# Layout of the projection tile of a recurrent layer: time innermost instead of gate column

### What does this kernel compute?

```python
x = x + _L0_cond_ref(x, cond_1024, ...)        # x1
xW = jnp.einsum('ntd,dg->ntg', x, Wx) + b      # the projection, 4 gates of 512
def step(carry, xw_t):
    prev_h, prev_c = carry
    a = xw_t + prev_h @ Wh
    i = jax.nn.sigmoid(a[:, :Hdim])
    f = jax.nn.sigmoid(a[:, Hdim:2 * Hdim])
    o = jax.nn.sigmoid(a[:, 2 * Hdim:3 * Hdim])
    g = jnp.tanh(a[:, 3 * Hdim:])
    next_c = f * prev_c + i * g
    next_h = o * jnp.tanh(next_c)
    return ((next_h, next_c), next_h)
```

### What does the change do?

The tile `xw` had, in each partition and half, 20 time slots of 64 gate columns; it now has 64 gate columns of 20 time slots. Its size is the same. The four slots that one sum adds were 64 values (256 bytes) apart and are now neighbours; columns were neighbours and are now 20 values (80 bytes) apart. The transpose and the projection's bias addition write into the new layout in the order they had, so that each value they write lies 80 bytes from the one before it, within a run of eight.

```diff
--- before.py
+++ after.py
@@ -135,10 +135,11 @@
         LEAD = GROUP // B
         SLOT_W = GATES * HG
-        xw = [sb(f"xw{i}", [P, 2, BT + LEAD, SLOT_W]) for i in range(2)]
-        stages = [xw[i][:].rearrange("p h t g -> p (h t g)")[:, 0:GATES * D] for i in range(2)]
+        xw = [sb(f"xw{i}", [P, 2, GATES * HC, B, BT + LEAD]) for i in range(2)]
+        stages = [xw[i][:].rearrange("p h k b t -> p (h k b t)")[:, 0:GATES * D] for i in range(2)]
@@ -701,7 +702,7 @@
                     else:
                         piece = int(unit[2:])
                         nh, g = divmod(piece, GATES)
-                        dst = xw[par][:, nh, LEAD:, g * HG:g * HG + HG].rearrange("p t (c b) -> p c t b", b=B)
+                        dst = xw[par][:, nh, g * HC:g * HC + HC, :, LEAD:].rearrange("p c b t -> p c t b")
                         src = ps_prep[piece % 2][:, 0:HC * TOK].rearrange("p (c t b) -> p c t b", c=HC, b=B)
                         bias = gate_bias[:, nh, g].unsqueeze(2).unsqueeze(3).broadcast_to([P, HC, BT, B])
                         last = tt(dst, src, bias, ALU.add)
@@ -710,14 +711,15 @@
 
             def turn_half(t, s, par, nh):
                 dve.wait_ge(rec_mm[nh], t + 1)
-                dst = xw[par][:, nh, s:s + LEAD].rearrange("p q (k b) -> p k q b", b=B)
+                dst = xw[par][:, nh, :, :, s:s + LEAD].rearrange("p k b q -> p k q b")
                 nc.vector.transpose(dst, ps_rec[nh][:, 0:GATES * HU]).then_inc(turn_done[nh], 1)
 
             def gate_inputs(t, s, par, nh):
 
                 dve.wait_ge(turn_done[nh], t + 1)
-                src = xw[par][:, nh, s + 1:s + 1 + LEAD].rearrange("p q g -> p g q")
-                nc.vector.tensor_reduce(inputs[nh], src, AX.X, ALU.add).then_inc(inputs_done[nh], 1)
+                src = xw[par][:, nh, :, :, s + 1:s + 1 + LEAD]
+                nc.vector.tensor_reduce(inputs[nh].rearrange("p (k b) -> p k b", b=B), src, AX.X,
+                                        ALU.add).then_inc(inputs_done[nh], 1)
 
             def products(t, nh):
```

### Where does the old version spend its time?

The page is one execution under the profiler, slowest core; times in us unless marked ns, Lnnn a source line. Parts: engine busy times, 40 slices in busy tenths (PEclk is TensorE's granted clock), DMA queues, the critical chain, the costliest instruction groups (busy, mean ns, idle before and its releaser), DMA issues. The chain is left out here.

```text
span 2775.3 us, 125811 instructions
## 1 busy us (share of the span) xinstructions
PE 2448.1 (88%) x57089; PEld 2117.6 (76%) x57089; DVE 1992.0 (72%) x8168; ACT 532.2 (19%) x2115; POOL 33.7 (1%) x12
## 2 busy tenths in 40 slices
PE   2445999999999999999999999999999999999996
PEld 1124888888888888888888888888888888888885
DVE  1101777777777777777777777777777777777776
ACT  0111221122211221122212221122112221122111
POOL 0310000000000000000000000000000000000000
PEclk9777999999999999999999999999999999999999
DMA  7861000000000000000000000000000000000000
GB/s 186 244 180 56 3 11 11 11 11 11 11 6 8 11 11 11 11 11 11 11 6 8 11 11 11 11 11 11 11 6 7 11 11 11 11 11 11 7 6 7
DMA packets 55135, 70.14 MB, mean 25 GB/s; under 512 B 10868, under 2 KB 43840, under 8 KB 53576
## 3 DMA queue, kind: packets, MB, share of 16 engines
q1 hardware_dynamic: 50056, 51.44, 7.0%
q10 hardware_dynamic: 4544, 10.67, 1.4%
HBM read 53.69 MB, written 8.39 MB: 22 GB/s over the span
## 5 line engine op out<-in xcount | busy, mean ns | idle before, releaser
L522 PE MATMUL ps_rec<-wh_parts,h_sb 128*32 128x256 bf16 x49152 | 1446.1, 274 | 160.1 <-DVE h_sb L745 152.5
L522 PEld LDWEIGHTS ps_rec<-wh_parts,h_sb 128*32 128x32 bf16 x49152 | 1224.1, 97 | 335.5 <-DVE h_sb L745 257.5
L714 DVE STREAM_TRANSPOSE xw<-ps_rec 128x256 f32<-128x256 f32 x1024 | 453.7, 443 | 283.7 <-PE ps_rec L522 283.7
L720 DVE TENSOR_REDUCE w_sb<-xw 128x64 f32<-128x256 f32 x1024 | 610.9, 597 | 17.6
L372 ACT ACTIVATE gates<-w_sb 128x64 f32<-128x64 f32 x1024 | 262.4, 256 | 1542.6 <-DVE w_sb L720 1542.6
L502 PE MATMUL ps_prep<-pool_region,wx_sb 128*128 128x128 f32 x4096 | 531.9, 282 | 0.9 <-DVE pool_region L699 0.9
L502 PEld LDWEIGHTS ps_prep<-pool_region,wx_sb 128*128 128x128 f32 x4096 | 478.4, 191 | 60.3 <-issue 60.0
L375 ACT ACTIVATE w_sb<-gates 128x16 f32<-128x16 f32 x1024 | 221.0, 216 | 478.7 <-DVE gates L731 478.7
L736 DVE SCALAR_TENSOR_TENSOR h_sb<-gates,w_sb 128x16 f32<-128x16 f32 x1024 | 174.6, 170 | 144.2 <-ACT w_sb L375 144.2
L726 DVE SCALAR_TENSOR_TENSOR w_sb<-gates 128x32 f32<-128x32 f32 x1024 | 196.9, 192 | 16.0
L741 DVE TENSOR_TENSOR h_sb<-h_sb 128x16 f32<-128x16 f32 x1024 | 178.9, 175 | 35.1
(11 more groups left out here) (96 smaller groups left out, 594.4 us busy)
## 6 DMA issues: line engine op xcount, KB each, us to landing
w_sb<-in_L_cond_W_dram SPq DMA_DIRECT2D x16, 2048.0 KB, 43.6
x_sb<-in_x_dram SPq DMA_DIRECT2D x512, 16.0 KB
out_dram<-w_sb SPq DMA_DIRECT2D x512, 16.0 KB
xw<-in_L_cond_Wh_dram ACTq DMA_DIRECT2D x4, 1024.0 KB
xw<-in_L_cond_Wx_dram ACTq DMA_DIRECT2D x4, 1024.0 KB
wx_sb<-in_L_cond_base_up_dram ACTq DMA_DIRECT2D x1, 1024.0 KB, 8.6
pool_region<-in_L_cond_W_dram SPq DMA_DIRECT2D x1, 1024.0 KB, 13.2
down_sb<-in_L_cond_base_down_dram ACTq DMA_DIRECT2D x4, 256.0 KB
```

Source lines behind the costliest of these rows:

```text
L522: last = nc_mm(ps_rec[nh][GROUP * j:GROUP * j + GROUP, 0:GATES * HU], h_bits[:, c, :, 1], rhs[:, :, u0:u0 + HU], start=(first and w == 0), ...
L714: nc.vector.transpose(dst, ps_rec[nh][:, 0:GATES * HU]).then_inc(turn_done[nh], 1)
L720: nc.vector.tensor_reduce(inputs[nh], src, AX.X, ALU.add).then_inc(inputs_done[nh], 1)
```

### How long did it take before?

| What | Value |
|---|---|
| Median of 3 runs | 2776.48 us (2765.38 to 2777.44) |
| Profiled execution, own time | 2777.22 us |
| Profiled execution, span | 2775.3 us |
| TensorE matmul busy | 2448.1 us, 88% |
| TensorE weight load busy | 2117.6 us, 76% |
| VectorE busy | 1992.0 us, 72% |
| ScalarE busy | 532.2 us, 19% |
| Mean granted TensorE clock | 0.979 of 2.4 GHz |

### Did it help?

New time over old: 0.9839, so faster.

The kernel after took 2728.9 us (median of 4 runs, 2716.94 to 2734.57) against 2774.64 us for the kernel before (4 runs, 2765.38 to 2777.44). The ratio is 0.9839, with a 95% interval of 0.9811 to 0.9866: 46 us, or 1.6%, faster. The forecast was 2900 us, slower.

A forecast was written before the change was run, and what follows sets the result against it. The prediction took the serial 512-step loop, closed by VectorE, as the bound. Transposes' added 0.59 us less 0.35 us saved, 0.24 us by 512 steps, gave +123 us: 2900 us, range 2780 to 3010.

The forecast's parts named there:

- the loop is closed by VectorE: In each step's loop, TensorE sat idle for VectorE's hidden state, 152.5 us in all, 0.29 us in the step shown.
- What a reduction of neighbours costs: Each VectorE reduction over 256 neighbouring values would take 401 ns, 196 ns less than the 597 measured with hopping reads.
- the 134 ns and 1.04 ns: Split of the 667 ns reduction of 512 neighbours: about 134 ns fixed and 1.04 ns a value.
- the second reduction's saving is cut off by the cell's tanh: The tanh ended 0.18 us before the hidden state began, limiting the second reduction's saving, counted as 0.15 us a step.
- I take one and a half times, as an estimate: Hopping writes cost one and a half times the hopping read's 196 ns per transpose; both transposes 0.59 us a step.
- Both lie on the loop: Both transposes' growth counts on the loop, the second standing ahead of the first half's products in VectorE's order.
- the forecast's own sum: Per step, both transposes' added time, 0.59 us, less the reductions' saving, 0.35 us: 0.24 us longer.
- the projection's own writes hop too, but where VectorE then waits for TensorE: The projection's writes (line 707) also hop, but fall where VectorE then waits for TensorE; no size given.
- The strongest way to faster: Transpose writes hide behind their own pass; 0.35 us a step goes, cut by TensorE's idle, near 2660 us; faster 0.17.

### Why was the prediction wrong?

The forecast was 2900 us, slower. The kernel took 2728.9 us, faster, and below the range of 2780 to 3010.

**The main cause of the measured gain.** The reductions now read neighbours and take 416 ns instead of 597, and both of those savings reach the loop that closes each step, while of the transposes' equal growth, 443 to 635 ns, only the first one's falls on it in full. The reading alone, in the old tile, took the kernel from 2777.7 to 2646.0 us; the hopping writes alone took it to 2909.3 us; both together gave 2728.9 us. By the median step, from one start to the next: +0.19 us behind the first transpose, -0.19 behind the first reduction, +0.08 behind the second transpose, -0.02 from the first half's product to the second reduction, and -0.18 from the second reduction to the second half's product, behind which VectorE finishes what TensorE waits for. That is -0.12 us with the rounding, and the step went from 4.87 to 4.75.

**That the loop is closed by VectorE: right.** TensorE waited for the hidden state 387 times in the kernel before and 387 times in the one after, for 152.5 and then 115.8 us.

**What a reduction of neighbours costs: right in size.** It was put at 401 ns and measured 416. One reduction of 512 neighbours, 667 ns, stood behind the 401, and one duration doesn't show how it splits into a fixed part and a price for each value, so the 134 ns and 1.04 ns that were used are not shown by it. The difference between 667 and 416 ns is 0.98 ns a value, if the two shapes have the same fixed part, which no run shows.

**That the second reduction's saving is cut off by the cell's tanh: nearly right in size, and not the path that counts.** 0.15 us was counted. The hidden state of the first half did move by 0.15: it began 0.36 us behind the reduction's start instead of 0.51, and 0.03 us behind the end of the tanh of the cell. But TensorE waits for the last part of this hidden state, which in VectorE's order stands behind the second half's product, and this product waits for the tanh of the gates that the second reduction has just summed. It began 0.03 us behind that tanh in both kernels, and 0.73 us behind the reduction's start instead of 0.91. So nothing was cut off: all 0.18 us reached the loop, with the reading alone changed as well (0.74 us). That 0.15 came near it is luck.

**"I take one and a half times, as an estimate": the step that failed first.** A transpose that hops at every value was put at +0.29 us. It measured +0.192, which is 0.98 times the 0.196 us counted for a hopping reduction. The trace before had a price for a hop, on the reading side, and no row gave a reason to raise it. For both transposes that was 0.59 us a step where 0.38 was measured, 0.21 us too much, or 105 us of the total. Distance has no part in it: with the writes 640 bytes apart instead of 80, the transpose took 634 ns.

By this case's traces a value written with a hop costs (635 - 443) / 256 = 0.75 ns more at a distance of 20 words of 4 bytes, and the same at 160 words. The Trainium skill, Vector Engine (DVE) Microarchitecture Reference, section on measured stream behaviour on trn2, has two prices for a destination that hops at every element, beside 1.05 ns a column for neighbours: 2.50 ns at +24 words and 1.71 ns at 4 KiB. By an estimate from these figures a hop adds 1.45 or 0.66 ns. Both distances of this case lie near the lower one; no run here had a step of 24 words.

**"Both lie on the loop": the step that failed second.** This step made the direction wrong: with the measured price the forecast's own sum, 0.384 us against 0.35 saved, would still have said slower, by some 17 us in all. It took both transposes' growth to lie on the loop in full. The second transpose is ahead of the first half's product in VectorE's order, but a successor that doesn't read its result starts before it has ended: 0.04 us before in the kernel before (where the tanh of the gates was what held it: with the reads alone changed it started 0.37 us behind the transpose's start instead of 0.40), and 0.15 us before with hopping writes. A copy that waits for nothing, put there, also started 0.48 us behind a transpose that lasts 0.63. So 0.19 us of growth cost 0.08, and that is 0.11 us a step of the gap. The rest is the 0.03 us by which the second reduction's saving was counted too low and 0.02 us behind the first half's product, less 0.01 by which the first reduction's was counted too high.

**That the projection's own writes hop too, but where VectorE then waits for TensorE: right in most steps.** The bias addition went from 418 to 608 ns. Only in one step in sixteen, where VectorE goes on from it without a wait for TensorE, did the step get longer, from 5.08 to 5.16 us.

**The strongest way to faster, 2660 us: right in its direction and not in its mechanism.** It had the writes hide entirely. They don't: the first transpose's reader waits for its full length. A kernel without their cost, with the reads alone changed, took 2646.0 us, so the size of what TensorE leaves open was about right. But the bound there was of two kinds: the steps with eight projection matmuls, where TensorE had no idle time left, took 4.72 us instead of 4.59, and in the others the second transpose began 0.16 us later than VectorE's order allowed, since it waited for its PSUM bank.

### What carries over to other kernels?

In these kernels an access that hops at each 4-byte value cost 0.71 ns a value more on VectorE where a reduction read (597 against 416 ns) and 0.75 where a transpose wrote (635 against 443), so moving the hop from a reduction to a transpose of the same size leaves busy time alone, and the question is which of the two has the reader that waits. Price a lengthened instruction twice: in full for the instruction that waits for its result, and by start-to-start time for one that only stands behind it in the queue. Savings and costs on one loop don't add: run each alone when they are of like size, since a wait in between (here for the second PSUM bank) swallows a saving and also hides a cost. Follow the loop through the order of the queue too: what TensorE waited for read nothing of the second half, and yet stood behind an instruction that did.

### What did the runs show of the hardware?

A transpose whose writes hop lets the next instruction of VectorE start 0.15 us before its own end. A reduction let it start 0.08 us before, and so did a transpose that writes neighbours (0.45 us long, the product 0.37 us behind its start, with the reads alone changed). So 0.07 us of the 0.19 that the hopping writes add to a transpose are overlapped by the next instruction.

The reduction's runs of four values start on an odd word in every other step, since they start at slot s+1 of rows of 20. In each of the sixteen steps of a group the first half's reductions took 0.42 us in the mean and the second half's 0.41, so an odd start cost nothing that shows. The projection's bias addition hops in its writes too, and it grew by about as much as the transpose, 190 ns for 256 values (418 to 608).
